# Head mixing of a fused four-part model: queries and values read from PSUM, product work divided anew

**Profiler page.** How to read it: one execution, slowest core, us unless ns; L and a number is a source line. 1 busy time by engine, 2 the same in 40 slices (tenths; PEclk the granted TensorE clock), 3 DMA queues, 4 the chain that set the end, 5 groups by cost and what they waited for, 6 DMA issues and landing times.

```text
span 264.3 us, 3619 instructions; the slowest of 8 cores (258.5 to 264.3 us)
## 1 busy us (share of the span) xinstructions
PE 219.2 (83%) x1354; PEld 164.2 (62%) x1354; DVE 157.6 (60%) x364; ACT 68.9 (26%) x228; POOL 81.8 (31%) x73
## 2 busy tenths in 40 slices
PE   5794039999995789999999089977999988999993
PEld 1362035667863456457765059865567988989892
DVE  2642023487459254526556994882338889888884
ACT  1100010387000114445112000011113465375230
POOL 3000000000019999980002944350000047527600
PEclk9569658999999597556999655997569999999999
DMA  5950031014730442344000000000000003310001
GB/s 145 280 202 29 28 85 49 27 54 111 196 107 5 164 150 69 113 163 164 4 0 0 0 2 0 0 2 0 0 0 0 2 2 133 132 66 2 0 0 33
DMA packets 7528, 16.64 MB, mean 63 GB/s; under 512 B 1461, under 2 KB 2677, under 8 KB 7512
## 3 DMA queue, kind: packets, MB, share of 16 engines
q1 hardware_dynamic: 6808, 15.95, 18.9%
q10 hardware_dynamic: 704, 0.47, 0.7%
HBM read 16.20 MB, written 0.22 MB: 62 GB/s over the span
## 4 chain that ended last, share of the span: by engine, by line
PE 55%; DVE 26%; DMA 9%; SPq 4%; ACT 2%; issue 2%; DVEq 0%; ACTq 0%
PE ps L838 10%; DMA b_out<-in_b_out 9%; PE ps L930 6%; DVE work L261 4%; PE ps L1075 3%; DVE hid_lo L815 3%; PE ps L951 3%; SPq L288 3%; DVE work L274 2%; PE ps L1158 2%; PE ps L1162 2%; PE ps L1160 2%; PE ps L1161 2%; PE ps L1159 2%; PE ps L990 2%
## 5 line engine op out<-in xcount | busy, mean ns | idle before, releaser
L838 PE MATMUL ps<-filler 128*128 128x512 bf16 x112 | 38.5, 478 | 2.0 <-POOL ones_t L306 1.1
L316 POOL TENSOR_TENSOR wa_lo<-raw_a,wa_hi 128x768 fp32r<-128x768 f32 x9 | 16.4, 1826 | 50.5 <-ACT db L478 50.1
L331 POOL CAST wa_hi<-raw_a 128x768 fp32r<-128x768 f32 x5 | 4.1, 823 | 76.5 <-DMA raw_d<-in_wdn 75.5
L838 PEld LDWEIGHTS ps<-filler 128*128 128x128 bf16 x112 | 12.6, 119 | 19.6 <-issue 13.9
L385 ACT ACTIVATE work<-ps,nmax 128x128 f32<-128x128 f32 (+1 forms) x48 | 18.4, 518 | 21.0 <-DVE nmax L622 21.0
L1075 PE MATMUL ps<-work,const 96*96 96x144 f32 (+1 forms) x48 | 14.2, 483 | 7.8 <-DVE work L266 7.5
L461 ACT ACTIVATE work<-ps 128x288 f32<-128x288 f32 x27 | 11.1, 412 | 28.7 <-PE ps L1162 28.5
L815 DVE TENSOR_TENSOR hid_lo<-work,hid_hi 128x288 fp32r<-128x288 f32 x27 | 17.8, 657 | 0.4
L1075 PEld LDWEIGHTS ps<-work,const 96*96 96x96 f32 x48 | 11.0, 260 | 10.8 <-issue 10.1
L322 POOL TENSOR_TENSOR wb<-raw_b,wb 64x768 fp32r<-64x768 f32 x9 | 16.8, 1868 | 0.7
L1158 PE MATMUL ps<-y_hi,wa_hi 128*128 128x288 f32 x54 | 16.7, 309 | 0.1
(11 more groups left out here) (228 smaller groups left out, 511.7 us busy)
## 6 DMA issues: line engine op xcount, KB each, us to landing
raw_a<-in_wgu_a SPq DMA_DIRECT2D x9, 384.0 KB, 4.2
raw_b<-in_wgu_b SPq DMA_DIRECT2D x9, 384.0 KB, 4.9
work<-in_wtok SPq DMA_DIRECT2D x5, 576.0 KB, 11.8
raw_d<-in_wdn SPq DMA_DIRECT2D x9, 288.0 KB, 5.2
w_qkv<-in_w_qkv SPq DMA_DIRECT2D x3, 436.5 KB
work<-in_tok_x SPq DMA_DIRECT2D x1, 480.0 KB, 3.6
w_out<-in_w_out SPq DMA_DIRECT2D x2, 144.0 KB
lora_b<-in_lora_b SPq DMA_DIRECT2D x1, 288.0 KB
```

What stands on the lines that cost most here:

```text
L838: mm(ps[:, bk, :], full(filler), filler[:, :].unsqueeze(1).to_broadcast([128, 4, 128]), start=True, stop=True)
```

**Old kernel.**

| what | before |
|---|---|
| time, median of 3 runs (lowest to highest) | 268.43 us (265.06 to 268.44) |
| profiled execution: span of its slowest core (no other time is recorded for it) | 264.3 us |
| spans of the eight cores | 258.5 to 264.3 us |
| busy of the span: PE, DVE, ACT, POOL | 83%, 60%, 26%, 31% |
| head mixing, first q/k/v matmul to last projection | 139.0 to 183.8 us |
| busy in that stretch: PE, DVE, ACT, POOL | 33.3, 32.8, 4.9, 19.5 us |

**Task.**

```python
def _sdpa_over_heads(q, k, v):
    scale = 1.0 / math.sqrt(q.shape[-1])
    s = jnp.einsum('bnqd,bnkd->bnqk', q, k) * scale
    a = jax.nn.softmax(s, axis=-1)
    return jnp.einsum('bnqk,bnkd->bnqd', a, v)
...
qkv = x @ W_attn.T
q, k, v = jnp.split(qkv, 3, axis=-1)
...
o1 = _sdpa_over_heads(q1, k1, v)
o2 = _sdpa_over_heads(q2, k2, v)
...
y = (o1 - lam_full * o2) * (1.0 - LAMBDA_INIT)
return y.reshape(B, N, H * 2 * hd) @ W_out.T
```

**Patch.** Queries and values are no longer copied: `head_pairs` reads q, and `head_values` reads v, directly from PSUM, and only k is copied to SBUF, with the scale folded in. All these products are made on VectorE, for tiles 0, 1, 2 in that order, the values in two pieces by output head. GpSimd only halves the value products of tiles 0 and 1, in two pieces each. The pair products are not halved any more; each half of the scores is summed by 8 matmuls of 144 columns, into a part of the bank that holds v. The value products of tile 2 are summed unhalved. The semaphore declarations are left out here.

```diff
@@ -40,8 +40,7 @@
 E1 = NE + 1
 JE = FE // 128
 NJ = E1 * JE
-MIX_ORDER = (0, 2, 1)
-POOL_HEADS = H // 3
+SCORES_AT = D
 SLOTS = 5
 SPLIT_AT = {5: 4, 6: 7, 7: 13, 8: 16}
 NT, TR = 3, 96
...
@@ -187,7 +186,7 @@
         inv_x = part(128, 8064, s=G, h=H, r=HD)
         lb = part(R, 8832, s=G, c=C, i=TB, j=HC)
         prod = [part(TR, 2304 * i, n=2304) for i in range(NT)]
-        qkvt = part(TR, 6912, t=NT, n=3, d=D)
+        kt = part(TR, 6912, t=NT, d=D)
         mix_m = part(TR, 8640, t=NT, r=2 * H)
         t_hid = part(128, 2304, s=4, n=N)
         s_hid = part(128, 2304 + 4 * N, s=4, n=N)
...
@@ -255,22 +254,24 @@
         def head_pairs(multiply, i, half):
 
             hd = HD // 2
-            qh, kh = (qkvt[:, i, n, :].rearrange("p (a m d) -> p m d a", a=H, m=2)[:, half] for n in range(2))
+            qh = ps[0:TR, 2 * i, 0:D].rearrange("p (a m d) -> p m d a", a=H, m=2)[:, half]
+            kh = kt[:, i].rearrange("p (a m d) -> p m d a", a=H, m=2)[:, half]
             dst = prod[i].rearrange("p (d m a b) -> p m d a b", d=hd, m=2, a=H)[:, half]
             shape = [TR, hd, H, H]
             return multiply(dst, qh.unsqueeze(3).to_broadcast(shape), kh.unsqueeze(2).to_broadcast(shape), ALU.mult)
 
-        def halved(add, i):
-
-            half = HD // 2 * H * H
-            return add(prod[i][:, 0:half], prod[i][:, 0:half], prod[i][:, half:2 * half], ALU.add)
-
-        def head_values(multiply, i, first=0, last=H):
-
-            vh = qkvt[:, i, 2, :].rearrange("p (b d) -> p b d", b=H)[:, first:last]
-            ph = mix[:, i, 0].rearrange("p a b -> p b a")[:, first:last]
-            dst = prod[i].rearrange("p (b a d) -> p b a d", b=H, a=H)[:, first:last]
-            shape = [TR, last - first, H, HD]
+        def halved(add, i, piece):
+
+            n = H // 2 * D // 2
+            at, of = piece * n, H // 2 * D + piece * n
+            return add(prod[i][:, at:at + n], prod[i][:, at:at + n], prod[i][:, of:of + n], ALU.add)
+
+        def head_values(multiply, i, c):
+
+            vh = ps[0:TR, 2 * i + 1, 0:D].rearrange("p (b d) -> p b d", b=H)
+            ph = mix[:, i, 0].rearrange("p a b -> p b a")[:, :, c * HC:(c + 1) * HC]
+            dst = prod[i].rearrange("p (b a d) -> p b a d", b=H, a=H)[:, :, c * HC:(c + 1) * HC]
+            shape = [TR, H, HC, HD]
             return multiply(dst, ph.unsqueeze(3).to_broadcast(shape), vh.unsqueeze(2).to_broadcast(shape), ALU.mult)
 
         block = ctx.enter_context(nc.Block())
...
@@ -338,18 +339,10 @@
                 pool.wait_ge(w_rounded, e + 1)
                 rests(e)
 
-            pool.wait_ge(mix_qk, 2)
-            for half in range(2):
-                ins = head_pairs(tt, 1, half)
-            ins.then_inc(prod_pool, 1)
-            pool.wait_ge(prod_pool, 1)
-            halved(tt, 1).then_inc(prod_pool, 1)
-            pool.wait_ge(mix_probs, 1)
-            head_values(tt, 0).then_inc(av_pool, 1)
-            pool.wait_ge(av_dve, 1)
-            halved(tt, 2).then_inc(av_pool, 1)
-            pool.wait_ge(mix_probs, 3)
-            head_values(tt, 1, 0, POOL_HEADS).then_inc(av_pool, 1)
+            for i in range(NT - 1):
+                pool.wait_ge(av_dve, 2 * (i + 1))
+                for piece in range(2):
+                    halved(tt, i, piece).then_inc(av_pool, 1)
             for e in range(SLOTS, E1):
                 pool.wait_ge(w_rounded, e + 1)
                 rests(e)
...
@@ -433,15 +426,23 @@
             square(2)
             for i in range(NT):
                 act.wait_ge(mix_proj, i + 1)
-                nc.scalar.mul(qkvt[:, i, 0, :], ps[0:TR, 2 * i, 0:D], QSCALE[2])
-                copy(qkvt[:, i, 1, :], ps[0:TR, 2 * i, D:2 * D]).then_inc(mix_qk, 1)
-                copy(qkvt[:, i, 2, :], ps[0:TR, 2 * i + 1, 0:D]).then_inc(mix_copied, 1)
-            for n, i in enumerate(MIX_ORDER):
-                act.wait_ge(mix_sub, n + 1)
+                nc.scalar.mul(kt[:, i], ps[0:TR, 2 * i, D:2 * D], QSCALE[2]).then_inc(mix_qk, 1)
+
+            def mix_exponents(i):
+                act.wait_ge(mix_sub, i + 1)
                 fn(mix[:, i], mix[:, i], ACT.Exp).then_inc(mix_exp, 1)
-            for n, i in enumerate(MIX_ORDER):
-                act.wait_ge(av_sum, n + 1)
-                copy(o[:, :, i * TR:(i + 1) * TR], ps[0:R, 2 * i:2 * i + C, 0:TR]).then_inc(mix_out, 1)
+
+            def mix_output(i):
+                act.wait_ge(av_sum, i + 1)
+                copy(o[:, :, i * TR:(i + 1) * TR], ps[0:R, 2 * i, 0:C * TR].rearrange("p (c n) -> p c n", c=C))\
+                    .then_inc(mix_out, 1)
+
+            mix_exponents(0)
+            mix_exponents(1)
+            mix_output(0)
+            mix_exponents(2)
+            mix_output(1)
+            mix_output(2)
 
 
             act.wait_ge(proj_done, 2 * G + 1)
...
@@ -740,40 +741,41 @@
                 for half in range(2):
                     head_pairs(tt, i, half).then_inc(prod_dve, 1)
 
-            def mix_softmax_in(i, n):
-
-                dve.wait_ge(score_sum, n + 1)
-                sc = ps[0:TR, 2 * i, 0:2 * H * H].rearrange("p (r b) -> p r b", b=H)
+            def mix_softmax_in(i):
+
+                dve.wait_ge(score_sum, i + 1)
+                sc = ps[0:TR, 2 * i + 1, SCORES_AT:SCORES_AT + 2 * H * H].rearrange("p (r b) -> p r b", b=H)
                 step(red(mix_m[:, i], sc, X, ALU.max))
                 tt(mix[:, i].rearrange("p m a b -> p (m a) b"), sc,
                    mix_m[:, i].unsqueeze(2).to_broadcast([TR, 2 * H, H]), ALU.subtract).then_inc(mix_sub, 1)
 
-            def mix_softmax_out(i, n):
+            def mix_softmax_out(i):
 
                 r, m = mix[:, i].rearrange("p m a b -> p (m a) b"), mix_m[:, i]
-                dve.wait_ge(mix_exp, n + 1)
+                dve.wait_ge(mix_exp, i + 1)
                 step(red(m, r, X, ALU.add))
                 step(rec(m, m))
                 step(tt(m, m, full(coef), ALU.mult))
                 step(tt(r, r, m.unsqueeze(2).to_broadcast([TR, 2 * H, H]), ALU.mult))
                 step(tt(mix[:, i, 0], mix[:, i, 0], mix[:, i, 1], ALU.add))
-                dve.sem_inc(mix_probs, 1)
+
+            def mix_values(i):
+
+                for c in range(C):
+                    head_values(tt, i, c).then_inc(av_dve, 1)
 
             mix_pairs(0)
-            dve.wait_ge(prod_dve, 2)
-            halved(tt, 0).then_inc(prod_dve, 1)
-            mix_pairs(2)
-            for n, i in enumerate(MIX_ORDER):
-                mix_softmax_in(i, n)
-                mix_softmax_out(i, n)
-                if n == 1:
-                    head_values(tt, i).then_inc(av_dve, 1)
-            step(head_values(tt, 1, POOL_HEADS))
-
-            third = [prod[1][:, n * POOL_HEADS * D:(n + 1) * POOL_HEADS * D] for n in range(3)]
-            step(tt(third[1], third[1], third[2], ALU.add))
-            dve.wait_ge(av_pool, 3)
-            tt(third[0], third[0], third[1], ALU.add).then_inc(av_dve, 1)
+            mix_pairs(1)
+            dve.wait_ge(mix_qk, 3)
+            head_pairs(tt, 2, 0).then_inc(prod_dve, 1)
+            mix_softmax_in(0)
+            head_pairs(tt, 2, 1).then_inc(prod_dve, 1)
+            mix_softmax_out(0)
+            mix_values(0)
+            for i in (1, 2):
+                mix_softmax_in(i)
+                mix_softmax_out(i)
+                mix_values(i)
 
 
             dve.wait_ge(proj_done, 2 * G + 2)
...
@@ -1068,57 +1070,55 @@
                         ins = mm(ps[0:TR, bk, 0:cols.stop - cols.start], y[0:R, c, i * TR:(i + 1) * TR],
                                  w_qkv[2][0:R, c, cols], start=c == 0, stop=c == C - 1)
                 ins.then_inc(mix_proj, 1)
-            def sum_scores(i, half=None, terms=HD // 2):
-
-                cols = slice(0, 2 * H * H) if half is None else slice(half * H * H, (half + 1) * H * H)
-                for d in range(terms):
-                    ins = mm(ps[0:TR, 2 * i, cols], ident[0:TR, 0:TR],
-                             prod[i].rearrange("p (d r) -> p d r", d=HD // 2)[:, d, cols], start=d == 0,
-                             stop=d == terms - 1)
+
+            def sum_scores(i, half):
+
+                first = half * H * H
+                pe.wait_ge(prod_dve, 2 * i + half + 1)
+                for d in range(HD // 2):
+                    ins = mm(ps[0:TR, 2 * i + 1, SCORES_AT + first:SCORES_AT + first + H * H], ident[0:TR, 0:TR],
+                             prod[i].rearrange("p (d r) -> p d r", d=HD // 2)[:, d, first:first + H * H],
+                             start=d == 0, stop=d == HD // 2 - 1)
                 return ins
 
-            def sum_values(i, terms=H):
+            def sum_values(i, c, terms):
 
                 for b in range(terms):
-                    for c in range(C):
-                        ins = mm(ps[0:R, 2 * i + c, 0:TR], prod[i][:, b * D + c * R:b * D + (c + 1) * R],
-                                 ident[0:TR, 0:TR], start=b == 0, stop=b == terms - 1)
```

(53 more changed lines are left out.)

**Outcome.** Change in run time: +0.82%.

| what | before | after |
|---|---|---|
| time, median (lowest to highest), 17 runs each | 267.11 us (263.99 to 268.72) | 268.93 us (267.05 to 273.09) |
| ratio, with 95% interval | | 1.0082 [1.0046, 1.0119] |
| head mixing, from the first q/k/v matmul to the end of the last projection, slowest core | 44.8 us | 46.9 us |
| the same on the other cores | 44.3 to 45.2 us | 46.9 us on six, 45.8 on one |
| from there to the first expert matmul, all cores | 10.5 to 13.6 us | 8.6 to 13.5 us |

The kernel became slower by 0.8%, which is clear of the noise, and the 2.1 us by which the mixing grew on the slowest cores are of that size. The forecast was 264.0 us. The ratio is that of fast runs alone (their median after is 268.6 us), and the profile after is of an execution in which one die was 1.7% longer than the other, but three of the other die's four cores show the same 46.9 us.

A forecast was written before the change was run, and what follows sets the result against it. One serial chain, mostly VectorE's and closed by TensorE, was taken to bound layer 2's head mixing; 5.2 us saved at full clock became 4.4 with part of the value sums at half clock: 268.4 - 4.4 = 264.0 us, range 259.5 to 268.5.

The forecast's parts named there:

- VectorE's chain: Head mixing of layer 2: six pair products, three softmaxes, exponentials and three value products let VectorE end near 172 instead of 179.8 us.
- TensorE at the full clock: End of the head mixing: value record 0.09 us, half sum 2.1 us, last projection near 178.5 us, 5.2 us saved.
- The size of the clock's toll: TensorE idles 3 to 4 us twice; part of the value sums at half clock, so 4.4 us saved instead of 5.2.
- the strongest way to the other side: Value sums of tiles 1 and 2 at 1.2 GHz, 4.0 us each, queued from 168.3; kernel 270 us; slower: chance 0.09.

**Why the prediction was wrong.**

**The main cause.** In the changed kernel TensorE waits twice ahead of its value sums: 3.55 us after the score sums and the three matmuls behind them, and 2.19 us after the value sums of tile 0. On the slowest core its granted clock fell from 1.00 to 0.50 in the first of these waits and stayed there to the end of the head mixing. With both waits filled by matmuls into a bank that nobody reads (fillers), and nothing else altered, the mixing took 38.9 us instead of 46.9 and the kernel 257.5 us, 0.9665 of the kernel before, instead of 268.9, 1.0082. That the fall of the clock turned the gain into a loss is shown.

The balance of the head mixing, on the slowest core of each kernel. Before, five waits of TensorE were filled, after, two:

| | clock as it came | clock held by fillers |
|---|---|---|
| before | 44.8 us | 43.1 us |
| after | 46.9 us | 38.9 us |

At one clock the change is worth 4.2 us (43.1 - 38.9). The clock takes 8.0 us from the new order and only 1.7 from the old one: 4.2 + 1.7 - 8.0 is a loss of 2.1. On the slowest core of the old order the value sums ran at 1.00 up to the last; but even on the one core whose clock stood at 0.50 from 169.3 us on, its mixing took only 45.2 us. At one clock VectorE's chain ended 7.2 us sooner in the new order (32.7 us after the mixing began instead of 39.9), and 3.0 of them went to a longer tail of TensorE behind it (6.2 us instead of 3.2). The whole kernels with the clock held took 0.9665 (after) and 0.9812 (before, [0.9733, 0.9891]) of the time of the kernel before, each measured in a session of its own.

**VectorE's chain: right.** The forecast let it end near 172 us, after six pair products of 2.09 us, three softmaxes and three value products; it ended at 171.8. A pair product took 2.10 us with q in PSUM, against 2.09 at best with q in SBUF, so the PSUM source gave and cost nothing in a product that runs alone. GpSimd no longer multiplies beside VectorE, where products of 2.09 us had taken up to 4.71; how much of the shorter chain comes from this, how much from the halvings that VectorE dropped and how much from the PSUM source, no run here separates. The Trainium skill, "GPSIMD Engine Reference", section "1. Specifications", says that GpSimd shares its SBUF interfaces with VectorE and that VectorE instructions with two SBUF inputs contend with it. The traces agree: with the old order's waits filled, a 24-column product with two SBUF inputs took 2.08 us beside GpSimd's value product and 0.18 alone.

**TensorE at the full clock: right.** Forecast was a last projection near 178.5, that is 39.5 us after the mixing began; with the clock held the mixing took 38.9. (The forecast let the last projection before end at 183.6; the trace has 183.8.)

**The size of the clock's toll: wrong, and this decided the outcome.** The step that failed is the term for the clock. The forecast saw the two waits and the danger, but put the likeliest case at "part of the value sums at half clock" and took 0.8 us for it off a saving of 5.2; the runs put it at 8.0 us. Every one of the 96 value records on the slowest core and all three projections ran at 0.50: the value sums of tiles 1 and 2 and the projections kept TensorE at work from 168.3 to 185.8 us and the clock did not rise. A sum of 12 matmuls took 4.05 us instead of 2.2, and each of three projections 1.9 to 2.0 instead of 1.1; from 168.3 these queued one behind the other, which gives 8 us. The forecast named this as the strongest way to the other side, with all value sums of tiles 1 and 2 at 1.2 GHz, a last projection near 185.5 and 270 us, and gave a slower kernel a chance of 0.09; it is what came: 186.0 and 268.9. The profile before held the warning in two places: score sums that ran at 0.50 to 0.51 for 12.5 us after a wait, and a last projection in a stretch at 0.59, soon after a wait of only 2.09:

```profile
179.84 1.60 PE L1084 MATMUL ps<-const,work 96*96 96x96 f32 x16 [2.09 <-DVE work L776]
...
181.50:184.00 2.50, 2.16 (x9) 2.15 (x10) 0.15 (x1) 0.69 (x2) 0.00 (x0) 0.59 0.00 0
```

Both should have counted for more than the sums that had run at 1.00 there.

The Trainium skill, "TensorE: Matmul & The Clock Gate", section "What's actually happening", describes a gate that sets the clock by how busy the array has been, with levels of 1.2 and 2.4 GHz and the slow one as the default. The trace agrees on the two levels: the granted clock within the mixing is 1.00 or 0.50, and 0.59 or 0.74 are means of stretches with both.

**The added work was not the cause by itself.** Tile 2's values are summed unhalved, 24 matmuls instead of the 12 that a halved tile needs. Halving them again on VectorE brought the mixing from 46.9 to 43.0 us at the half clock, and the kernel to 265.8 us (0.9959 [0.9909, 1.0008]), so this alone also removes the loss. At the full clock the 12 added matmuls take 2.0 us of TensorE (two sums of 2.20 us instead of 1.18); how much of it the mixing would save with the clock held was not run. It is the second factor of one product: more work on TensorE, at half its speed.

**One thing left out.** The stretch after the mixing, a layer norm with TensorE in its chain, depends on the clock that it inherits: 10.4 to 13.6 us before and after, on the cores where it starts at 0.50, by how soon the clock comes back, and 8.55 where it starts at 1.00, as on all cores of both filled kernels. The forecast had no term for it. On the slowest core it took 13.5 us before and after, and over the eight cores it was shorter after (11.4 us on average instead of 13.0), so it explains none of the loss, but 5 us of what the fillers won on the slowest core.

**What to carry to other kernels.**

When a change shortens the chain of another engine, list the waits of TensorE that it makes or moves and price what follows each at both clocks; if the answer differs by more than the gain, fill the waits in the same change. Fill all of them: in both orders filling the first alone bought nothing, since faster sums reach the next wait sooner. And keep the longest serial run of small matmuls, here the value sums, from starting right behind an idle stretch; that was not tried here.

**What the runs showed of the hardware that was not expected.**

- TensorE was at work with hardly a gap from 168.3 to 185.8 us, on matmuls of 96 columns in fp32, and the clock stayed at 0.50 for the whole 17.5 us. On one of eight cores, same program, it came back earlier, and the mixing took 45.8 us there instead of 46.9.
- The return of the clock varies by core as well: with the first wait alone filled in the new order, the clock fell on all eight cores; seven took 45.3 to 46.9 us, and one, on which it was back at 1.00 by 172 us, 40.5. With all waits filled all eight cores agreed within 0.1 us.
- A 24-column product of two SBUF inputs (0.18 us alone) that began while GpSimd was at work ended 0.04 to 0.05 us after GpSimd's instruction did: 166.51 + 2.08 against 164.23 + 4.31 with the old order filled, 173.12 + 0.55 against 171.01 + 2.62 before, 161.26 + 0.69 against 161.90 after. A `TENSOR_REDUCE` and a subtraction with one of its inputs in PSUM, 0.45 us each, kept their time beside such instructions. So in the old order a softmax that started 2.7 us sooner lost 1.9 us of it there.
- A pair product, whose k is read with a step of 16 elements, takes 2.10 us for 1152 elements, wherever q lies; a value product of the same 1152 elements takes 1.31 us. Whether the step is the reason was not tried.
